# Order of the roots and router exponentials beside the experts, and of the root in the last block

**Trace summary.** How to read it: one execution, slowest core, us unless ns; L and a number is a source line. 1 busy time by engine, 2 the same in 40 slices (tenths; PEclk the granted TensorE clock), 3 DMA queues, 4 the chain that set the end, 5 groups by cost and what they waited for, 6 DMA issues and landing times.

```text
span 1335.3 us, 21895 instructions; the slowest of 8 cores (1331.5 to 1335.3 us)
## 1 busy us (share of the span) xinstructions
PE 1220.8 (91%) x7678; PEld 726.6 (54%) x7678; DVE 997.7 (75%) x2155; ACT 638.2 (48%) x884; POOL 288.8 (22%) x380
## 2 busy tenths in 40 slices
PE   6989899999999989999999889899999998898777
PEld 3444445544468765454444677555544457775336
DVE  5967797899746588969996465888899944674854
ACT  5578655454434436545544343465455434333232
POOL 1014111010213442110112235211010222351231
PEclk9988999999999999999999999999999999998798
DMA  5011100200002311020000023110210002222101
GB/s 136 1 40 36 49 25 17 64 15 11 25 1 72 89 54 40 10 64 16 17 9 25 24 83 84 33 39 12 56 26 9 9 25 87 64 63 58 39 1 52
DMA packets 56956, 52.86 MB, mean 40 GB/s; under 512 B 10992, under 2 KB 45968, under 8 KB 56848
## 3 DMA queue, kind: packets, MB, share of 16 engines
q1 hardware_dynamic: 56848, 51.45, 14.1%
HBM read 33.12 MB, written 0.13 MB: 25 GB/s over the span
## 4 chain that ended last, share of the span: by engine, by line
PE 51%; DVE 23%; issue 7%; ACT 7%; POOL 1%; DMA 0%; SPq 0%; DVEq 0%; ACTq 0%; POOLq 0%
PE banks L1227 12%; PE banks L1250 8%; PE banks L1274 6%; DVE unused L539 4%; PE banks L855 4%; PE banks L1307 3%; PE banks L809 3%; PE banks L789 3%; DVE earlier L537 3%; PE banks L864 3%; DVE prob_sum L961 2%; ACT probs L1151 2%; DVE x L1024 2%; PE banks L1746 1%; DVE swapped L488 1%
## 5 line engine op out<-in xcount | busy, mean ns | idle before, releaser
L1151 ACT ACTIVATE probs<-banks 128x768 f32<-128x768 f32 (+1 forms) x192 | 186.3, 970 | 216.4 <-PE banks L1227 200.2
L961 DVE TENSOR_TENSOR prob_sum<-prob_sum,probs 128x768 f32<-128x768 f32 (+1 forms) x192 | 201.6, 1050 | 51.3 <-POOL probs L1092 33.9
L1092 POOL TENSOR_SCALAR_AFFINE_SELECT probs<-probs 128x256 f32<-128x256 f32 x168 | 82.5, 504 | 582.6 <-ACT probs L1151 582.6
L1250 PE MATMUL banks<-probs,values 128*64 128x512 f32 (+3 forms) x960 | 186.9, 486 | 0.0
L537 DVE TENSOR_REDUCE earlier<-banks 128x1 f32<-128x512 f32 x192 | 123.1, 682 | 32.7 <-PE banks L809 32.2
L809 PE MATMUL banks<-kh,qh 64*128 64x512 f32 (+3 forms) x576 | 127.7, 392 | 17.3 <-DVE maxima L539 13.3
L1227 PE MATMUL banks<-qh,kh 64*128 64x512 f32 (+2 forms) x576 | 114.0, 407 | 19.4 <-ACT probs L1151 10.7
L1227 PEld LDWEIGHTS banks<-qh,kh 64*128 64x128 f32 x576 | 53.8, 184 | 116.7 <-issue 51.9
L809 PEld LDWEIGHTS banks<-kh,qh 64*128 64x128 f32 x576 | 61.7, 185 | 93.8 <-issue 52.2
L1016 DVE TENSOR_TENSOR probs<-banks,prob_sum 128x1024 f32<-128x1024 f32 x48 | 58.7, 1222 | 71.4 <-ACT prob_sum L1176 43.5
L539 DVE CUSTOM_DVE_ANT_0 unused<-banks,causal,earlier 128x128 bf16<-128x128 f32 (+1 forms) x192 | 97.6, 545 | 14.4 <-PE banks L809 12.5
(11 more groups left out here) (275 smaller groups left out, 2330.4 us busy)
## 6 DMA issues: line engine op xcount, KB each, us to landing
swapped<-raw SPq DMA_DIRECT2D x272, 64.0 KB, 2.0
wgu<-in_wg_dram SPq DMA_DIRECT2D x56, 128.0 KB, 2.2
wgu<-in_wu_dram SPq DMA_DIRECT2D x56, 128.0 KB, 2.3
wd<-in_wd_dram SPq DMA_DIRECT2D x56, 128.0 KB, 2.4
wq<-in_wq_pairs_dram SPq DMA_DIRECT2D x4, 512.0 KB, 3.8
wo<-in_wo_pairs_dram SPq DMA_DIRECT2D x4, 512.0 KB, 4.2
shift_row<-maxrow SPq DMA_DIRECT2D x104, 2.0 KB
mixed<-in_x_dram SPq DMA_DIRECT2D x2, 256.0 KB, 3.4
```

Of the source, the lines that this page charges most:

```text
L961: dve.tensor_tensor(to, to, m.probs[s % PROBS][:, :, column:column + HALF - q0], ALU.add).then_inc(m.now.s_add_v, 1)
L1092: pool.affine_select(out=part, in_=part, compare_op=ALU.is_ge, fill=0.0, base=0, pattern=[[0, 2], [1, P]], channel_multiplier=-1).then_inc ...
L1151: act.activation(to[:, :, q0:HALF], scores.rearrange("p (i q) -> p i q", i=2)[:, :, q0:HALF], ACT.Exp, scale=1.0 / math.sqrt(HD)).then_inc ...
L1250: mm = pe.matmul(heads[i * HD:(i + 1) * HD, q0:HALF], m.values[k_slot(kh)][:, (kt + x) % 4, g * HD:(g + 1) * HD], probs[:, i, column:colum ...
```

**Starting point.**

| what | value |
|---|---|
| timed runs | median 1341.82 us, 1336.5 to 1440.11 (3 runs) |
| the profiled execution | 1337.05 us, span 1335.3 us (slowest core) |
| TensorE busy (PE) | 1220.8 us, 91% |
| VectorE busy (DVE) | 997.7 us, 75% |
| ScalarE busy (ACT) | 638.2 us, 48% |
| GpSimd busy (POOL) | 288.8 us, 22% |
| granted TensorE clock, core by core | 0.967 to 0.972 of full speed |

**Reference program.**

```
x = layernorm(x)
x0 + memory_branch(x) + decoder(x)          # T = 1024, C = 128
for l in range(4):                          # decoder
    h = rms(x, ln1[l]); x = clip(x + attention(h), -100, 100)   # 16 heads of 64, 4 key heads, rotary, causal
    h = rms(x, ln2[l])
    p = softmax(h @ wr[l]); top 2 of 8, rescaled to a sum of 1
    x = clip(x + sum_e share[e] * ((silu(h @ wg[l,e]) * (h @ wu[l,e])) @ wd[l,e]), -100, 100)
rms(x, w) = x * rsqrt(mean(x * x) + 1e-5) * w
```

**Patch.** The first root, the turn and the router of the second half, its exponential, its second part (`largest`) and its last part (`shares`) stand one visit or a few slots later in the expert stage; so does the root of the next block's first norm, whose product on VectorE now stands behind the weighing of that visit. Ahead of both roots ScalarE's table set with Ln and Exp is named by hand. In the last block the root stands behind the second exponential, and the norms behind the third score. (LAST_VISIT[0] is 7.)

```diff
-           (3, 2): (("turn", 1, 0),), (4, 2): (("router", 1),)}
+           (4, 1): (("turn", 1, 0),), (5, 0): (("router", 1),)}
-PE_NEXT = {(10, 0): (("norm", 2, 0),), (10, 1): (("key", 2, 0), ("query", NEXT)), (10, 2): (("query", NEXT + 1),),
-           (11, 0): (("value", 2, 0),), (11, 1): (("query", NEXT + 2),), (11, 2): (("value", 2, 1),),
+PE_NEXT = {(10, 1): (("norm", 2, 0),), (10, 2): (("key", 2, 0), ("query", NEXT)),
+           (11, 0): (("query", NEXT + 1), ("value", 2, 0)), (11, 1): (("query", NEXT + 2),), (11, 2): (("value", 2, 1),),
-PE_OWN = {(10, 0): (("norm", 2, 0),), (10, 1): (("key", 2, 0),), (10, 2): (("own_norm", 0),), (11, 0): (("own_query", 0),),
+PE_OWN = {(10, 1): (("norm", 2, 0),), (10, 2): (("key", 2, 0), ("own_norm", 0)), (11, 0): (("own_query", 0),),
...
-            if i == 3:
+            if i == 4:
                 normal(dve, m, group["moe1"], 1)
-            if i == 9:
-                normal(dve, m, group["next"], 0)
             gated(i)
             if i == 2:
                 vector_unit(dve, m, plan, place["output", 1, OUTPUT_PIECES - 1])
                 dve.wait_ge(m.now.s_unit, place["turn", 0, 0] + 1)
                 dve.wait_ge(m.now.s_sum, 4)
                 squares(dve, m, group["moe1"], 1)
-            if i == 4:
+            if i == 5:
                 split_rest(dve, m, plan, place["turn", 1, 0])
-            if i == 6:
+            if i == 7:
                 picks[1].largest()
             coarse_next(i, 1)
             if i:
                 weigh(i - 1)
+            if i == LAST_VISIT[0] + 2:
+                normal(dve, m, group["next"], 0)
             if i == 5:
                 picks[1].differences(plan)
-            if i == 7:
+            if i == 8:
                 picks[1].shares()
             if i == LAST_VISIT[0] + 1:
                 clip(0)
...
             silu(i)
-            if i == 2:
+            if i == 3:
+                act.preload_act_table_set("natural_log_exp_and_others")
                 root(act, m, group["moe1"], 1)
-            if i == 3:
+            if i == 4:
                 scalar_unit(act, m, plan, place["turn", 1, 0])
-            if i == 5:
+            if i == 6:
                 router_exponentials(act, m, 1)
-            if i == 8:
+            if i == LAST_VISIT[0] + 2:
+                act.preload_act_table_set("natural_log_exp_and_others")
                 root(act, m, group["next"], 0)
...
-OWN_BESIDE = {(0, 0): (("own_branch",),), (1, 0): (("own_norm", 1), ("norm", 1, 0)), (2, 0): (("own_query", 2), ("key", 1, 0)),
+OWN_BESIDE = {(0, 0): (("own_branch",),), (2, 0): (("own_norm", 1), ("norm", 1, 0)), (2, 1): (("own_query", 2), ("key", 1, 0)),
...
-        root(act, m, 0, 1)
         for s in range(steps + MIX_LAG):
             if s < steps:
                 exponentials(s)
+            if s == 1:
+                root(act, m, 0, 1)
```

**Estimate beforehand.** TensorE was taken as the bound in the first three blocks' expert stages; 10.5 us there plus 2 in the last block, 1337.05 - 12.5, gave about 1325, stated as 1326 us, range 1317 to 1338.

**Outcome.** Run time went down by 1.2%.

The changed kernel takes 1323.11 us (median of 4 runs, the fastest 1321.69), the kernel before beside it 1339.94 us. The ratio is 0.9882, with a 95% interval of 0.9866 to 0.9898: by that ratio 15.8 us less, clear of the measurement and within 2%. (Runs in which the cores of one die had a much lower clock, here one of each series, near 1430 us, are left out of all ratios.) The profiled execution took 1324.51 us, 12.5 us less than the one before; its span is 1322.8 us.

What follows compares the result with a forecast made beforehand.

Steps and rivals of the forecast that it cites:

- 3.5 us in each expert stage, 10.5 in three: Expert stages of the first three blocks: at most 4.6 us a block saved, 3.5 staying after later waits, 10.5 for three.
- 0.9 us at the first root, from slack: First root in the expert stage: moved later, it gets the same slack as the second root, taken as 0.9 us a block.
- 1.0 us at the router: Router's exponential in the expert stage: moved later, it gets the same slack, taken as 1.0 us a block.
- 2.7 us at the second root, 1.5 of idle and 1.2 of slow restart: Second root, put behind the next SiLU: 1.5 of 3.17 us idle saved, plus 1.2 us of slow TensorE restart, each block.
- The vanished loads are otherwise off TensorE's path: ScalarE's table loads that vanish: apart from the second root's wait, they were claimed to be off TensorE's path; no size given.
- The strongest way to end slower: VectorE's packed visit delays gating product and next norm, key, query: 5 us and cold clock in three blocks, about 1350 us.
- 2 us in the last block: Last block: second score no longer waits for the first exponential behind the root; up to 4.6 us, 2 taken.

**Why the prediction was right, and where its steps missed.**

The forecast was 1326 us, from a sum of 12.5 us; measured were 1323.11 us and, by the ratio to the kernel before, 15.8 us less.

The main cause is the second root, the one of the next block's first norm. Before, ScalarE ran it, with its table loads, ahead of a SiLU that TensorE waited for: 3.10 us of idle TensorE in each expert stage (mean of 24), and products at a granted clock of 0.50, 1.2 GHz, behind it. Moving that root alone behind the SiLU of its visit, with its norm and the joint table of logarithm and exponential, brought the kernel to 0.9909 of the time before (1332.51 against 1344.2 us), and the idle there to 0 in all 24 stages. That is as much as all the changes in the expert stages together, 0.9913. The rest comes from the last block: with that part alone undone the kernel took 1332.63 us, 0.9913 instead of 0.9882, so it is worth 4.2 us.

The profiled executions differ by 12.5 us, exactly the forecast sum, but that is chance: they compare the slowest core of one run with that of another, and the mean over the cores fell by 16.3 us. Of these, 10.0 lie in the three expert stages and 5.4 in the last block.

Step by step:

- **3.5 us in each expert stage, 10.5 in three.** Met: from the second to the last down product (the third matrix of an expert) a stage fell from 88.27 to 84.92 us, 3.35 us, 10.05 in three. Part of this is luck. The forecast added terms of 4.6 us and took 1.1 off for later waits that it did not name; the measured terms are 0.93, 0.43 and 1.98 us, so two of them were too large and the deduction made up for it.
- **0.9 us at the first root, from slack.** The size is right: the three visits around it take 15.75 instead of 16.68 us. But the order need not be the cause. With the table of logarithm and exponential named by hand and nothing moved, the same stretch took 15.75 us too. At a lower clock it took 17.44 us with the table alone, 17.44 with the moves alone, 17.40 with both and 17.90 with neither: either is enough, and the second adds nothing.
- **1.0 us at the router.** Mis-sized: 0.43 us. TensorE's idle 1.06 us ahead of one down product, for VectorE's weighing behind a part of the router, went, and the window from 422 to 431 us filled up (busy 9.00 of 9.00). But the same wait came back one visit later with 0.68 us, because that part on VectorE moved one visit later too.
- **2.7 us at the second root, 1.5 of idle and 1.2 of slow restart, as the router's last part, clip and squares crowd one visit.** The mechanism was right and the sum too large: 1.98 us. TensorE still waits 1.94 us for the gated product, behind 7.8 us of nearly unbroken VectorE work. The square in that line took 1.67 us instead of 0.70. The slow restart was lessened, not removed: six products in that place took 2.57 us before, and at 445.30 in the changed kernel single ones still take 0.53 to 0.63 us, where 0.39 is the usual time; in 10 of the 24 stages it is gone. With the router's two later parts on VectorE back in the visits before, no idle was left there in any stage, and a stage took 1.2 us less at equal clock (85.43 against 86.66 us, both at 0.90).
- **The vanished loads are otherwise off TensorE's path.** In the changed order nothing contradicts this: without the two lines that name the table a stage takes 86.68 us, with them 86.66, both at a clock of 0.902. The timed runs of the two orders lie about 5 us apart (0.9919 against 0.9882), but were made at different clocks. What the forecast did not see is that in the old order the loads did lie on that path: the two lines alone made the kernel 8.3 us faster (0.9938, interval 0.9915 to 0.9961). There each root with the SiLU behind it paid for a load of 1.28 us twice, and TensorE's next gate product waited for that SiLU; with the load in the middle gone the idle at the second root fell from 3.24 to 1.97 us, and the six products behind it ran at full clock in 1.62 us. The moves hide the same waits, so the effects overlap: 8.3 us for the table and 12.2 for the second root with its table do not add up.
- **The strongest way to end slower: the router's last part, clip and squares delay the next gated product, with a slow restart behind it.** It did not happen in the whole change, but it is real. With the first root and the router moved and the second root left where it was, the kernel took 1353.16 us against 1344.2, 1.0066. TensorE then stood idle for 6.07 us in a stage instead of 3.10 (mean of 24), and in one read closely six products after the gap took 2.90 us, at a granted clock of 0.50. So the first group of moves is no gain by itself. Nor does it add to the move of the second root: at equal clock a stage with both is as long on one die as with the second root alone (86.66 and 86.79 us) and longer on the other (85.89 and 83.78 us), since what it wins up to the router, 1.5 and 1.1 us, is lost again at the second root. With the router's two later parts on VectorE back in their old visits that loss goes, and a stage takes 85.43 us at the first die's clock, the shortest of these. That it is the router's last part that does it is read from the chain of waits; it was not put back alone in that kernel.
- **2 us in the last block.** Too small: 4.2 us by the timed runs, 5.4 by the traces, from the start of the last down product to the end, mean over the cores. The forecast took 2 of at most 4.6, since it had only the second score run in the wait. That score started right behind the product ahead of it, where TensorE had waited 4.16 us, but the third score followed, and the first product with the values. In both kernels the norms' turns on TensorE end 11 us after the start of the last down product; in the changed one the third score and the first of these products are done by then too, which took 3.9 us before. That the masks would still wait for the norm on VectorE was right: the first product with the values waited 1.23 us for a mask.

The Trainium skill, "ScalarE: Activation LUTs", section "Table sets: the hidden batching unit", says that a logarithm followed by an exponential needs one table load, as one set has both. The trace before disagrees as long as nobody names that set: logarithm and exponential each had a load of its own, of 1.28 us, at 435.19 and 441.09 us at the second root; with the set named, one is left. Its section "What ACT_TABLE_LOAD costs" adds a drain of about 1380 ns to a load of about 1283 ns; here the load took 1.28 us and the exponential started 1.30 us after the load had started (408.11 to 409.41 us), so no such drain shows on this path.

What stays open: why the kernel in the new order without the named table took 5 us more than the whole change in the timed runs, when its expert stages are as long at equal clock; and why removing the last idle time at the second root, clearly gone in the trace, left the time at 0.9887. In those runs the clock from down 8 on was 0.88 where the changed kernel had 0.97 to 1.00, but whether that is a consequence or chance was not told apart. Not tested is the whole change with the first root and the router left as they were and only the named table there.

**What to carry to other kernels.**

Where an in-order engine holds a short side task between two results that the bottleneck engine waits for, put the task behind the result, and follow what it brings with it: the first half of this change, alone, was a loss of 8.9 us, and in its trace the tail of that half stands in the one visit whose chain was already the longest. Look at the automatic table loads in the trace before reordering anything: in the old order two lines gave 8.3 us, against 15.8 for everything. And test the parts of a change alone, as their gains overlap.

**What the runs showed of the hardware.**

The clock granted to TensorE in the same instructions differed between dies and runs. In the run with the second root alone moved, whose first five visits are those of the kernel before, cores of one die went from the second to the fifth down product in 17.7 to 18.0 us and cores of the other in 16.7. The window from 404 to 422 us on core 0 and then on core 7:

```profile
404.00:422.00 18.00, 17.84 (x101) 15.57 (x100) 11.62 (x21) 8.73 (x10) 5.66 (x6) 0.85 0.23 68
```

```profile
404.00:422.00 18.00, 17.41 (x104) 14.92 (x103) 12.35 (x26) 8.75 (x10) 5.61 (x6) 0.96 0.25 75
```

TensorE is about equally busy in both (17.84 and 17.41 us); the clock column, 0.85 against 0.96, is the difference. A stretch of a few visits can be compared between two kernels only after that column has been read.

VectorE's 128x512 square ahead of the second root took 0.70 us before and 1.67 us in the changed kernel (at 440.94). GpSimd's timeline of the changed kernel has a subtraction on two operands beside it:

```profile
440.49 1.57 POOL L1106 TENSOR_TENSOR kl<-wgu,kh 128x512 fp32r<-128x512 f32 x1
```

Before, GpSimd had nothing between 437.85 and 440.42 us, and the square ran in this gap:

```profile
439.33 0.69 DVE L455 TENSOR_TENSOR square<-x 128x512 f32<-128x512 f32 x1
```

This holds in every trace. Line 455 runs 112 times on the 8 cores of a kernel. In the four kernels in which the router's last part stands ahead of the second root's squares, the same 24 of them, one in each expert stage, meet that subtraction, and each takes 1.63 to 1.66 us in the timeline; the other 88 meet none and take 0.67 to 0.70 us. In the four others, the one with the router's two parts moved back among them, none meets it and all 112 take 0.67 to 0.70 us. So about 1 us of the crowded chain goes with this overlap. The overlap alone does not always do it: in the kernel before, some products with the root (line 471) ran beside the same subtraction for 0.6 us and still took 0.69 us, while others took up to 1.81 us. What tells the two apart was not tested.
